# A fused attention-mask and mixture-of-experts kernel: where twin rows are joined, and the order of the second plan

**Profiler page.** How to read it: one execution, slowest core, us unless ns; L and a number is a source line. 1 busy time by engine, 2 the same in 40 slices (tenths; PEclk the granted TensorE clock), 3 DMA queues, 4 the chain that set the end, 5 groups by cost and what they waited for, 6 DMA issues and landing times.

```text
span 401.0 us, 6566 instructions
## 1 busy us (share of the span) xinstructions
PE 367.5 (92%) x2018; PEld 202.8 (51%) x2021; DVE 228.9 (57%) x819; ACT 216.8 (54%) x422; POOL 134.1 (33%) x114
## 2 busy tenths in 40 slices
PE   8859889889999999999999999999999999998950
PEld 4314478467755688548955444444444444433310
DVE  1899999998998689852636652332415150505000
ACT  3594877484773696353121475455555647363620
POOL 2201121110534331322303363544536354544231
PEclk9977999999999999999999999999999999999995
DMA  7999971084676542467423444535354454544432
GB/s 215 384 386 382 391 249 13 15 242 130 188 133 184 161 76 32 52 147 172 50 33 79 80 63 97 83 77 107 54 106 66 93 86 78 103 65 96 52 45 33
DMA packets 29353, 51.12 MB, mean 127 GB/s; under 512 B 4614, under 2 KB 7942, under 8 KB 29318
## 3 DMA queue, kind: packets, MB, share of 16 engines
q0 software_dynamic: 9920, 22.16, 32.9%
q1 hardware_dynamic: 19110, 28.40, 20.2%
q10 hardware_dynamic: 288, 0.13, 0.1%
HBM read 28.60 MB, written 22.09 MB: 126 GB/s over the span
## 4 chain that ended last, share of the span: by engine, by line
PE 74%; DMA 9%; DVE 7%; ACT 4%; issue 3%; SPq 1%; POOLq 0%; POOL 0%; DVEq 0%; ACTq 0%
PE gate_up L1292 20%; PE down L1327 15%; PE gate_up L1281 14%; PE gate_up L1288 6%; DMA out_dram<-y_sb,idx 4%; PE turned_x L1263 4%; DMA out_dram<-y_sb,tmp 4%; PE down L1318 3%; PE turned_h L1302 2%; DMA xs<-in_x_dram 2%; PE down L1117 2%; DVE ge_words L1721 2%; PE front L1244 1%; PE front L1155 1%; ACT x L711 1%
## 5 line engine op out<-in xcount | busy, mean ns | idle before, releaser
L1292 PE MATMUL gate_up<-w_gu,xT 128*128 x200 | 89.9, 593 | 0.8 <-DVE hT L2036 0.7
L550 POOL DMA_INDIRECT out_dram<-y_sb,idx x25 | 49.6, 1985 | 73.9 <-DMA out_dram<-y_sb,tmp 26.6
L2031 DVE SCALAR_TENSOR_TENSOR h<-gate_up,p_t,silu 128x256 f32<-128x256 f32 x34 | 16.4, 482 | 80.9 <-ACT silu L745 72.0
L1281 PE MATMUL gate_up<-xT,w_shgu 128*128 128x128 f32 x512 | 59.9, 276 | 1.1 <-ACT xT L722 1.1
L1281 PEld LDWEIGHTS gate_up<-xT,w_shgu 128*128 128x128 f32 x512 | 58.6, 192 | 3.3 <-issue 2.0
L772 ACT ACTIVATE y_sb<-down,gates 128x512 f32<-128x512 f32 x50 | 34.2, 687 | 43.4 <-PE down L1327 28.4
L1292 PEld LDWEIGHTS gate_up<-w_gu,xT 128*128 128x128 f32 x200 | 36.3, 190 | 39.2 <-issue 39.1
L529 POOL DMA_INDIRECT xg<-x_rows,idx x34 | 40.2, 1182 | 36.4 <-DMA x_rows<-payl 15.5
L1327 PE MATMUL down<-w_dn,hT 128*128 x100 | 47.2, 596 | 0.0
L745 ACT ACTIVATE silu<-gate_up,p_t 128x256 f32<-128x256 f32 x34 | 16.1, 473 | 49.1 <-PE gate_up L1292 31.7
L2014 DVE COPY sim<-w_gu 128x2048 f32 x36 | 41.9, 1223 | 0.3 <-issue 0.2
(11 more groups left out here) (222 smaller groups left out, 508.3 us busy)
## 6 DMA issues: line engine op xcount, KB each, us to landing
w_gu<-in_L_ffn_gate_up_w_dram SPq DMA_DIRECT2D x8, 1024.0 KB, 12.2
xs<-in_x_dram SPq DMA_DIRECT2D x4, 1024.0 KB, 6.4
w_dn<-in_L_ffn_down_w_dram SPq DMA_DIRECT2D x8, 512.0 KB, 10.7
out_dram<-xs SPq DMA_DIRECT2D x4, 1024.0 KB, 6.4
x_rows<-x SPq DMA_DIRECT2D x4, 1024.0 KB, 5.1
out_dram<-y_sb POOLq DMA_DIRECT2D x16, 256.0 KB, 4.4
w_gu<-in_ctx_dram SPq DMA_DIRECT2D x4, 256.0 KB, 5.3
xg<-x_rows,idx POOLq DMA_INDIRECT x34, 4.1
```

The lines of the kernel that those rows point to most:

```text
L550: G.indirect_dma_start(out=out[0:2 * N, :] if t < EARLY else out[:, :], out_offset=bass.IndirectOffsetOnAxis(ap=rows, axis=0), in_=y_sb[:, ...
L1281: mm = TE.matmul(g_b[j % 2][:, f * P:(f + 1) * P], w_shgu[:, c, f * P:(f + 1) * P], xT[:, x_slot(j), c], start=(c == 0), stop=(c == DC - 1))
L1292: mm = TE.matmul(g_b[j % 2][:, :], xT[:, x_slot(j), c], w_gu[:, bass.ds(experts[n] * (DC * F2) + c * F2, F2)], start=(c == 0), stop=(c == ...
```

**Starting point.**

| what | value |
|---|---|
| median of three runs | 403.53 us (402.61 to 404.11) |
| profiled execution: its time, its span | 402.77 us, 401.0 us |
| busy share of the span: PE, ACT, DVE, POOL | 92%, 54%, 57%, 33% |
| PE busy from 240 to 372 us | 130.71 of 132.00 us |
| PE busy from 372 to 401 us | 14.52 of 29.00 us |
| chain that ended last, 74% of it PE; scatters of both kinds | 4% and 4% of the span |
| starts of the last eight scatters (tiles 26 to 33), us | 350.50, 357.70, 363.27, 370.74, 376.19, 381.75, 387.50, 392.72 |

**Task.**

```python
x = x + tanh(g_xattn[0]) * xattn(ctx_512, layernorm(x), Wq, Wk, gamma)      # top-k mask of ctx similarities
# mixture of experts, on hidden = layernorm(x), T = 2048 rows, D = 512, I = 256, E = 8, K = 2
shared = silu(h @ shared_gate_w) * (h @ shared_up_w) @ shared_down_w
top_val, top_idx = top_k(h @ router_w, 2)
probs = zeros.at[arange(T)[:, None], top_idx].set(sigmoid(top_val))
gu = einsum('etd,edf->etf', probs.T[:, :, None] * h[None], gate_up_w)
gate, up = split(gu, 2, axis=-1)
expert_out = einsum('eti,eid->etd', silu(gate) * up, down_w)
x = x + tanh(g_ffn[0]) * (shared + expert_out.sum(axis=0))
```

**Modification.**

1. `fold` of a mixed tile is done by TensorE between the two halves of the `up` that follows it, and not behind that `up` (for tile 30: ahead of it); on ScalarE `folded_y` goes ahead of `silu_of` (for tile 30: behind two pieces of `stage_down`).
2. In the second plan, TensorE does `down(19)` and `down(20)` earlier, ScalarE `turned_rows(7)` later and `y_of(20)` earlier, VectorE `gate(22)` and `gate(25)` earlier.
3. Three filling products (`warm(4, 3)`) ahead of the second block's logits are gone.
4. New helpers (`y_slot`, `y_user`, `y_at`, `CHAIN`) allow a third result buffer and another order of scatters, but with `Y_FROM = 100` and `CHAIN` in plain order they name the same buffers and the same waits as before.

```diff
+    Y_FROM = 100
...
+    def y_slot(j):
+        return j % 2 if j < Y_FROM else (j - Y_FROM) % 3
...
-            def up(j):
+            def up(j, folds=None):
...
                     for c in range(DC):
+                        if c == DC // 2 and folds is not None:
+                            fold(folds)
                         for r in range(4):
...
             silu_of(20)
-            turned_rows(7)
             silu_of(21)
             y_of(19)
             silu_of(22)
+            turned_rows(7)
             turned_rows(8)
+            y_of(20)
             silu_of(23)
-            y_of(20)
             turned_h(23)
...
+            folded_y(43)
             silu_of(45)
             turned_rows(30)
-            folded_y(43)
             y_of(44)
...
             turned_h(47)
-            folded_y(46)
             stage_down(8, 0)
             stage_down(8, 1)
+            folded_y(46)
             silu_of(48)
...
             pe.wait_ge(y_done, 2)
-            warm(4, 3)
             turn_logits(1)
...
             count_pairs(1)
+            down(19)
+            order_columns(1)
             up(22)
-            order_columns(1)
             pe.wait_ge(rank_used, 4)
             table(3)
-            down(19)
             turn_rows(7)
+            down(20)
             order_units()
             turn_rows(8)
             up(23)
             name_rows(1)
-            down(20)
             up(24)
...
-            up(45)
-            fold(43)
+            up(45, 43)
...
-            fold(46)
-            up(48)
+            up(48, 46)
...
             place_units()
+            gate(22)
             read_plan(1)
-            gate(22)
...
             weight_of(10)
+            gate(25)
             find_twins(2)
             scatter_rows()
-            gate(25)
```

More of the change, by code:

```diff
@@ L65, in flamingo_gated_block @@
     MIXED = (9, 12, 15, 18, 21, 24, 27, 30, 32)
+    CHAIN = (0, 1, 2, 3, 4, 5, 6, 7, 8, 9, 10, 11, 12, 13, 14, 15, 16, 17, 18, 19, 20, 21, 22, 23, 24, 25, 26, 27, 28, 29, 30, 31, 32, 33)
     def column_of(t):
@@ L80, in flamingo_gated_block @@
     NJ = len(JOBS)
+    Y_FROM = 100
+    assert Y_FROM % 2 == 0
     def mixed_at(j):
@@ L93, in x_slot, with y_user @@
         return n % RT if kind == "S" else 2 + n % 2
+    def y_slot(j):
+        return j % 2 if j < Y_FROM else (j - Y_FROM) % 3
+    def y_user(j):
+        last = [k for k in range(j) if y_slot(k) == y_slot(j)]
+        return last[-1] if last else None
     def job_of(kind, n):
@@ L235, in flamingo_gated_block, with y_at @@
         etab_u = tmp[0:1, 3, 64:64 + UNITS].bitcast(I32)
+        def y_at(j):
+            return y_sb[:, y_slot(j)] if y_slot(j) < 2 else tmp[:, 0, :]
         unit_gu = sim[:, :, :, :].rearrange("p b i n -> p b (i n)")
@@ L511, in shared @@
                 pool.wait_ge(base_out[n // RT], 16)
-                G.dma_start(out_v[n // RT][:, n % RT], y_sb[:, j % 2], accum_op=ALU.add).then_inc(shared_out[j % 2], 16)
+                G.dma_start(out_v[n // RT][:, n % RT], y_at(j), accum_op=ALU.add).then_inc(shared_out[j % 2], 16)
             def gather(t):
@@ L541, in scatter @@
                     pool.wait_ge(scatter_ready, 1)
-                if t == 0:
+                if CHAIN.index(t) == 0:
                     for m in range(2):
@@ L545, in scatter @@
                 else:
-                    pool.wait_ge(scattered, 16 * t)
-                if t == EARLY:
+                    pool.wait_ge(scattered, 16 * CHAIN.index(t))
+                if CHAIN.index(t) == EARLY:
                     for m in range(2):
@@ L551, in scatter @@
                                      out_offset=bass.IndirectOffsetOnAxis(ap=rows, axis=0),
-                                     in_=y_sb[:, j % 2, :], in_offset=None, compute_op=ALU.add
+                                     in_=y_at(j), in_offset=None, compute_op=ALU.add
                                      ).then_inc(scattered, 16)
@@ L766, in y_of @@
                 act.wait_ge(y_ps, j + 1)
[L767 to L772, removed]
+                k = y_user(j)
+                if k is not None and is_m(k):
+                    act.wait_ge(scattered, 16 * CHAIN.index(JOBS[k][1]) + 16)
+                elif k is not None:
+                    act.wait_ge(shared_out[k % 2], 16 * s_count_like(k) + 16)
+                if y_slot(j) == 2 and k is None:
+                    act.wait_ge(scatter_ready, 1)
+                A.activation(y_at(j), y_b[j % 2][:, :], ACT.Copy, scale=gates[:, 1:2]).then_inc(y_done, 1)
             def stage_down(m, g):
@@ L786, in folded_y @@
                 act.wait_ge(fold_ps, mixed_at(j) + 1)
-                A.copy(y_sb[:, j % 2], f_b[0][:, :]).then_inc(folded, 1)
+                A.copy(y_at(j), f_b[0][:, :]).then_inc(folded, 1)
             act.dma_start(wqk[:, 0], wq).then_inc(wqk_in, 16)
@@ L974, in _ @@
             stage_down(1, 1)
+            folded_y(25)
             silu_of(27)
             turned_rows(12)
-            folded_y(25)
             y_of(26)
@@ L991, in _ @@
             stage_down(2, 1)
+            folded_y(28)
             silu_of(30)
             turned_rows(15)
-            folded_y(28)
             y_of(29)
@@ L1008, in _ @@
             stage_down(3, 1)
+            folded_y(31)
             silu_of(33)
             turned_rows(18)
-            folded_y(31)
             y_of(32)
@@ L1025, in _ @@
             stage_down(4, 1)
+            folded_y(34)
             silu_of(36)
             turned_rows(21)
-            folded_y(34)
             y_of(35)
@@ L1042, in _ @@
             stage_down(5, 1)
+            folded_y(37)
             silu_of(39)
             turned_rows(24)
-            folded_y(37)
             y_of(38)
@@ L1059, in _ @@
             stage_down(6, 1)
+            folded_y(40)
             silu_of(42)
             turned_rows(27)
-            folded_y(40)
             y_of(41)
@@ L1243, in fold @@
                     pe.wait_ge(folded, m)
-                TE.matmul(f_b[0][:, :], fold_m[:, m * P:(m + 1) * P], y_sb[:, j % 2], start=True,
+                TE.matmul(f_b[0][:, :], fold_m[:, m * P:(m + 1) * P], y_at(j), start=True,
                           stop=True).then_inc(fold_ps, 1)
@@ L1552, in _ @@
             turn_h(26)
-            up(27)
-            fold(25)
+            up(27, 25)
             turn_rows(12)
@@ L1565, in _ @@
             turn_h(29)
-            up(30)
-            fold(28)
+            up(30, 28)
             turn_rows(15)
@@ L1578, in _ @@
             turn_h(32)
-            up(33)
-            fold(31)
+            up(33, 31)
             turn_rows(18)
@@ L1591, in _ @@
             turn_h(35)
-            up(36)
-            fold(34)
+            up(36, 34)
             turn_rows(21)
@@ L1604, in _ @@
             turn_h(38)
-            up(39)
-            fold(37)
+            up(39, 37)
             turn_rows(24)
@@ L1617, in _ @@
             turn_h(41)
-            up(42)
-            fold(40)
+            up(42, 40)
             turn_rows(27)
```

**Effect.** Change in run time: -1.1%.

| | before | after |
|---|---|---|
| median, us | 403.37 (402.61 to 404.11, 4 runs) | 399.12 (398.90 to 399.41, 4 runs) |
| ratio to before, 95% interval | | 0.9893 (0.9877 to 0.9908) |
| span of the profiled execution, us | 401.0 | 397.7 |

The kernel became faster by about 4.25 us, or 1.1%. To see where, I cut both spans at three marks that stand at the same place of the program in both: the start of the second plan's counting product (`msumx`, one column), the start of the up product of job 26, and the start of the last scatter.

What follows compares the result with a forecast made beforehand. The prediction took TensorE as the bound from the second plan to about 355 us, then the chain of scatters to the end. Tail, plan and filling products: 403.5 - 2.1 - 1.5 - 0.2 = 399.7 us, range 398.2 to 401.8.

Steps and rivals of the forecast that it cites:

- The plan's term: Second plan: TensorE's two stalls of 0.76 and 0.70 us go, 1.5 us that moves everything after it, folds too.
- the filling products: Removing them frees perhaps 0.6 us of TensorE, but a wait for VectorE should eat most: 0.2 us.
- The tail's term: Folds and scatters at the end: earlier fold and copy back bring scatters forward, of which about 2.1 us reaches the end.
- The plan's later names: Second plan: its names come about 1 us later, which the gathers have slack for.
- the chain of scatters from tile 27 on: Bound from about 355 us to the end: from tile 27's scatter on, each waits for the one before.
- Tile 27's scatter: Tail: copy back can begin at about 353.3 instead of 355.90, bringing this scatter forward by some 2.5 us.
- Tile 30's late copy back: Tail: it follows two weight copies (1.99 us), so its scatter starts near 374.1 instead of 376.19, leaving about 2.1 us.
- TensorE's wait of 1.29 us ahead of tile 30's fold: Tail: this wait goes, but lies off the path.
- a wait for VectorE at 98.56 us: After the removed filling products: should eat most of their perhaps 0.6 us of TensorE, leaving 0.2 us.

**Why the prediction was right, and which terms were off.**

The forecast was 399.7 us, the measured median 399.12 us. Direction and place were right. Of the three terms the plan's was too small by 1 us, the filling products gave nothing, and the tail's had the right size in part by luck, since the forecast left TensorE's share of it off the path.

- **Main cause.** Two separate gains. In the second plan two waits of TensorE and a short third one are gone: from the plan's counting product to the up product of job 26 it needs 31.32 instead of 33.80 us, 2.48 us less. And the scatters of the mixed tiles start earlier behind folds that no longer stand behind a whole up product, which shortens the rest up to the last scatter from 161.51 to 159.51 us. With the plan's order alone the kernel took 400.22 us, with the folds alone 401.55 us, beside 403.02 us of before on the same chip: gains of 0.72% and 0.37%, together the 1.07% of the whole.

- **The plan's term, forecast as 1.5 us, was 2.48 us.** The step that failed was to add up the idle times in brackets (0.76 and 0.70 us). The distance of starts tells the cost: the down product ahead of the second stall was followed 2.69 us after its start, and 1.72 us in the kernel after, so that this stall cost 0.97 and not 0.70 us; the first cost 0.91 us at one start and 0.27 us at the next. A third wait of TensorE, near 231 us and for VectorE's gate, was left out and gave 0.3 us. The Trainium skill, page "Perfetto Trace Analysis", section "Tensor Engine Instruction (MATMUL, LD_WEIGHTS)", says that the profiler computes the end of a matmul from its size and does not observe it; these distances agree, since 0.27 us of idle time lay under the down product's own bar.

- **Which edit removed the stalls.** The forecast named three: turned rows of tile 7 later on ScalarE, the down product of job 20 earlier on TensorE, the gate of job 22 earlier on VectorE. With ScalarE's order put back the kernel took 399.26 us and the plan 31.32 us, so the first does nothing. With the gate of job 22 put back it took 400.98 us: the up product behind the plan's names started 1.70 us later. In its profiled execution the second plan took even 34.63 us, but there 1.70 us more were lost to TensorE's clock, which fell to the lower level. So TensorE's order keeps its whole gain only with VectorE's gate moved too; VectorE's move without TensorE's was not run.

- **The plan's later names** were forecast to be harmless, and were: they come 0.48 us later after the counting product (12.05 against 11.57 us), and no wait for a gather appeared on TensorE.

- **The tail's term, forecast as 2.1 us, was 2.00 us, but by another sum.** The forecast took the chain of scatters from tile 27 on for the bound, and it was: with tile 30's fold alone in its new place, TensorE reached the last fold 1.25 us earlier (151.65 us from the up product of job 26, against 152.90 us before), and the last scatter still started at 161.40 us, as in the old order. Tile 27's scatter came 2.13 us earlier instead of some 2.5 us, because its copy back stood behind two weight copies on ScalarE until 352.39 us, though the fold had ended at 351.82 us. Tile 30's late copy back did hold up that tile's scatter, as forecast, which came 2.41 us earlier. But that was not what capped the gain: with tile 30 put back, its scatter followed the one before 0.86 us sooner (5.43 against 6.29 us), and ahead of tile 32's scatter GpSimd then stood idle for 6.18 us until the last fold was copied back. The step that failed was to leave TensorE's wait of 1.29 us ahead of tile 30's fold off the path: there it was while the scatters came late, and no longer once they came earlier. These lines, from ScalarE's timeline of before and of after, show the two delays:

```profile
370.05 0.69 ACT L772 ACTIVATE y_sb<-down,gates 128x512 f32<-128x512 f32 x1 [2.14 <-DMA out_dram<-y_sb,idx]
```

```profile
350.49 1.99 ACT L801 COPY xs<-w_dn 128x1024 f32 x2 [0.60 <-issue]
```

Before, ScalarE could write tile 30's scaled rows only once tile 28's scatter had landed, and TensorE's fold at 370.79 waited for them. With the seven other folds moved and tile 30 put back, that wait was 0.44 instead of 1.29 us, and TensorE reached the last fold 0.87 us earlier (152.03 us); with all of them moved, 1.24 us earlier (151.66 us). Tile 32's scatter starts 2.50 us after the start of that fold (383.99 - 381.49). Had TensorE stayed at 152.90 us, that scatter would have come about 0.9 us earlier than before and not 2.13 us (an estimate: 152.90 + 2.50 = 155.40 us, against 156.29 us before). So the earlier scatters shortened TensorE's path too, and the end needed both. In the kernel after, TensorE's path ends last by a little; with ScalarE's order put back in the plan the scatters did, and tile 32's scatter started 0.16 us later. Tile 30's new place is worth 0.25 us in one pair of traces, and the medians do not show it (398.94 us with it put back, 399.12 us after).

- **The filling products, forecast as 0.2 us, gave about nothing.** In two traces with equal clocks up to there, the counting product came at 197.41 us with them (the kernel before) and at 197.34 us without (the kernel after with tile 30 put back). The forecast let a wait for VectorE at 98.56 us eat the gain; that wait is 0.53 us in the traces of both kernels. What ate it is a wait for ScalarE in the place of the products, 0.50 us in the kernel after:

```profile
87.78 0.30 PE L1199 MATMUL front<-ident,tmp 128*128 128x128 f32 x1 [0.50 <-ACT tmp L746]
```

- **What stays open.** The kernel with of all folds tile 30's alone in its new place took 401.18 us and the one with the plan's order alone 400.22 us, though the marked stretches from the counting product on agree within 0.06 us. Only the second of the two has the filling products; their removal by itself was not run. Which of the two halves of the folds' change, TensorE's place or ScalarE's order, moved the scatters was not separated by a run; in the traces tile 27's fold starts 1.74 us earlier from the up product of job 26 (121.13 against 122.87 us), and the copy back follows it 0.39 us sooner (1.43 against 1.82 us).

**What to carry to other kernels.**

Price a stall on TensorE by the distance from one start to the next against the same pair elsewhere in the trace, not by the idle time in brackets. Where an engine waits because another runs its list in order, look for the one pair of edits that has to come together: here work moved ahead of a wait on TensorE kept its whole gain only with VectorE's dependent gate done before a longer piece. When two chains run side by side to the end, look for a wait of the one that the other ends before calling it off the path: here earlier scatters also took 0.85 us off a wait of TensorE, and which chain came last then differed between two traces with the same tail.

**What the runs showed of the hardware that was not expected.**

**A scatter's issue on GpSimd stretches when VectorE copies weights at the same time.** Tile 28's scatter at 363.27 and, for comparison, tile 26's at 350.50, in the kernel before, from GpSimd's timeline, and the weight copies beside the first from VectorE's:

```profile
350.50 1.58 POOL L550 DMA_INDIRECT out_dram<-y_sb,idx  x1 [1.88 <-DMA out_dram<-y_sb,idx]
...
363.27 3.43 POOL L550 DMA_INDIRECT out_dram<-y_sb,idx  x1 [2.65 <-DMA out_dram<-y_sb,tmp]
```

```profile
361.97 4.64 DVE L2014 COPY sim<-w_gu 128x2048 f32 x4
```

and tile 28's scatter with the folds alone in their new places, from the same two views:

```profile
360.99 1.58 POOL L566 DMA_INDIRECT out_dram<-y_sb,idx  x1 [2.55 <-DMA out_dram<-y_sb,tmp]
```

```profile
362.41 4.63 DVE L2028 COPY sim<-w_gu 128x2048 f32 x4
```

Before, tile 28's scatter starts 1.30 us into VectorE's four copies, 4.64 us in all, and holds GpSimd for 3.43 us instead of the 1.58 us of the scatter at 350.50, away from them. With the folds alone it starts 1.42 us ahead of the copies and takes 1.58 us; in the kernel after it starts 0.70 us ahead of them (359.84 against 360.54 us) and takes 2.20 us. The step from tile 28's to tile 29's scatter went from 7.47 us (370.74 - 363.27) to 5.74 us with the folds alone (366.73 - 360.99) and 6.27 us in the kernel after (366.11 - 359.84). That this reached the end is not shown: the next scatter, tile 30's, then waited for its copy back, for 5.77 us with the folds alone. The Trainium skill, page "SBUF — State Buffer", section "SBUF: two separate sides", says that GpSimd can't write the descriptors of its transfers while VectorE holds the port pair that both share, as f32 copies within SBUF make it do; these durations agree with it.

**In one execution a wait of TensorE cost twice.** With the gate of job 22 put back TensorE idled 1.63 us. In the profiled execution its granted clock was then 0.63 between 212 and 214 us, 0.50 and 0.53 in the two microseconds behind, and 1.00 from 216 us on, and the next up product took 1.70 us longer (5.23 against 3.53 us). In the kernel before, an idle time of 0.70 us ahead of the same product was followed by full clock. Not every such wait is followed by the lower level: one of 1.60 or 1.61 us near 80 us stands in all eight traces, and the clock fell behind it, between 82 and 86 us, in two of them (the kernel after, and the one with tile 30's fold alone moved). The ten runs with the gate put back spread over 3.7 us (399.19 to 402.87), the four of the kernel after over 0.5 us; how far the clock did that is not shown.
